# Sums of the even and odd experts read back inside the expert block; attention weights multiplied in the first choosing stage

### Which function is being tuned?

```python
x = L0_attn_x                                            # 2 x 1024 tokens, 256 wide
x = x + 0.5 * ffn0(layernorm(x));  x = x + attn0(layernorm(x));  x = x + 0.5 * ffn0(layernorm(x))
x = x + 0.5 * _L1_ffn_ref(_layernorm(x))                 # moe_a: 64 experts, top 6, and a shared expert
x = x + _L1_attn_ref(_layernorm(x))                      # latent attention (MLA), 16 heads
x = x + 0.5 * _L1_ffn_ref(_layernorm(x))                 # moe_b: the same experts again

# inside _L1_ffn_ref
scores = softmax(x @ gate_w.T); topk_w, topk_idx = top_k(scores, 6)
# each token goes to a slot of its experts (capacity 384 an expert)
eo = einsum('ecf,edf->ecd', silu(g) * u, w_down)         # g, u: the slots times w_gate, w_up
y = zeros_like(x).at[st].add(eo[se, pos_c] * weights)
return y + shared_swiglu(x)
```

### What does the change do?

The combining block is gone. Its loads, adds and stores stand at the end of the expert block, the sum of the even experts first, each sum with a wait on its own count of finished scatter-adds. The absorbed weights are loaded on the queue of the first choosing block, behind the loads of that block, and multiplied there behind the engines' other work; a wait for the shared expert's last accumulation comes before that on TensorE.

```diff
 def big_moe_stage(core, name, cleared, absorbed=None, final=False):
-    big_moe_route(core, name, cleared)
-    big_moe_experts(core, name)
-    big_moe_combine(core, name, absorbed, final)
+    big_moe_route(core, name, cleared, absorbed)
+    big_moe_experts(core, name, final)
...
 # big_moe_route
+        if absorbed:
+            absorbed.inputs(ctx, sem)
...
             shared.sync(sp)
+            if absorbed:
+                absorbed.sync(sp)
...
+            shared.tensor_end(pe)
+            if absorbed:
+                absorbed.tensor(pe)
...
+            if absorbed:
+                absorbed.scalar(act)
...
             dve.wait_ge(carried, 2 * GROUPS + 1)
+            if absorbed:
+                absorbed.vector(dve)
...
 # big_moe_experts
+        part = two("part", [P, TILES, D])
...
             over_steps(sp, step)
+            for i in range(2):
+                sp.wait_ge(added[i], 16 * CT * (E1 // 2))
+                for g in range(GROUPS):
+                    sp.dma_start(part[i][:, tiles(g), :], sum_views[i][:, tiles(g), :]).then_inc(part_in[i][g], 16)
+            if final:
+                out = io["out"].rearrange("(t p) d -> p t d", p=P)
+                for g in range(GROUPS):
+                    sp.wait_ge(summed, GROUPS + g + 1)
+                    sp.dma_start(out[:, tiles(g), :], X[:, tiles(g), :]).then_inc(stored, 16)
+                sp.wait_ge(stored, 16 * GROUPS)
...
             output(E1 - 1, 1, E1 // 2)
+            for i in range(2):
+                for g in range(GROUPS):
+                    dve.wait_ge(part_in[i][g], 16)
+                    if i:
+                        dve.wait_ge(summed, g + 1)
+                    dve.tensor_tensor(X[:, tiles(g), :], X[:, tiles(g), :], part[i][:, tiles(g), :], ALU.add
+                                      ).then_inc(summed, 1)
...
 # SharedExpert
+    def tensor_end(self, pe):
+        pe.wait_ge(self.hidden_done, self.NC * GROUPS + 1)
+        pe.wait_ge(self.added, GROUPS + 1)
...
-def big_moe_combine(core, name, absorbed, final):
...
```

More of the change, by code:

```diff
@@ L888, in big_moe_stage, with big_moe_route @@
 def big_moe_stage(core, name, cleared, absorbed=None, final=False):
-    big_moe_route(core, name, cleared)
-    big_moe_experts(core, name)
-    big_moe_combine(core, name, absorbed, final)
-def big_moe_route(core, name, cleared):
+    big_moe_route(core, name, cleared, absorbed)
+    big_moe_experts(core, name, final)
+def big_moe_route(core, name, cleared, absorbed):
     nc, io, X, B = core.nc, core.io, core.X, core.bank
@@ L1115, in _, with big_moe_experts @@
                 pool.wait_ge(scattered[par], 16 * GT * K1 * GROUPS // 2)
-def big_moe_experts(core, name):
-    nc, io, B = core.nc, core.io, core.bank
+def big_moe_experts(core, name, final):
+    nc, io, X, B = core.nc, core.io, core.X, core.bank
     W = 2 * FA + FBM
@@ L1175, in big_moe_experts @@
         added = [sem(f"added{i}") for i in range(2)]
+        part_in = [[sem(f"part_in{i}{g}") for g in range(GROUPS)] for i in range(2)]
+        summed = sem("summed")
+        stored = sem("stored")
         block = ctx.enter_context(nc.Block())
+        tiles = lambda g: slice(GT * g, GT * g + GT)
+        sum_views = [s.rearrange("(t p) d -> p t d", p=P) for s in core.sums[name]]
         x_view = core.slots_x.rearrange("(e p j) d -> p e (j d)", p=P, j=CT)
```

### What does the profiler show before the change?

How to read it: one execution, slowest core, us unless ns; L and a number is a source line. 1 busy time by engine, 2 the same in 40 slices (tenths; PEclk the granted TensorE clock), 3 DMA queues, 4 the chain that set the end, 5 groups by cost and what they waited for, 6 DMA issues and landing times. The chain is left out here.

```text
span 2830.9 us, 53406 instructions
## 1 busy us (share of the span) xinstructions
PE 2366.3 (84%) x17192; PEld 2042.6 (72%) x17192; DVE 1889.3 (67%) x3680; ACT 1592.6 (56%) x3017; POOL 1304.2 (46%) x1188
## 2 busy tenths in 40 slices
PE   6975659765899995469999999999999773999994
PEld 5863448643899994348887888888788542999993
DVE  5544546463688885458886886788588562788884
ACT  4332224242688884137775775677577351788883
POOL 0000001067588886035553554455355066688784
PEclk9995579877899997679999999999999887999997
DMA  8444100022688885265000000000000022788885
GB/s 319 172 76 80 37 8 1 18 81 101 185 207 202 204 207 140 68 230 206 0 0 1 0 0 1 1 0 1 1 0 0 18 91 90 210 209 201 200 208 152
DMA packets 197043, 277.90 MB, mean 98 GB/s; under 512 B 51456, under 2 KB 137280, under 8 KB 196800
## 3 DMA queue, kind: packets, MB, share of 16 engines
q1 hardware_dynamic: 132416, 225.37, 26.0%
q0 software_dynamic: 64512, 50.96, 9.4%
HBM read 157.42 MB, written 143.79 MB: 106 GB/s over the span
## 5 line engine op out<-in xcount | busy, mean ns | idle before, releaser
L2119 DVE TENSOR_REDUCE att_bias<-low 128x1 f32<-128x1024 f32 x256 | 312.2, 1220 | 179.7 <-PE low L1905 179.7
L2046 ACT CAST att_turned_hi<-high 128x512 fp32r<-128x512 f32 x512 | 275.5, 590 | 253.4 <-PE high L1915 245.8
L1350 POOL DMA_INDIRECT moe_a_sum<-moe_a_e_y,moe_a_e_row x192 | 310.9, 1619 | 84.6 <-issue 61.3
L1350 POOL DMA_INDIRECT moe_b_sum<-moe_b_e_y,moe_b_e_row x192 | 304.1, 1584 | 91.2 <-issue 67.3
L2160 DVE TENSOR_TENSOR att_turned_lo<-high,att_turned_hi 128x512 fp32r<-128x512 f32 x512 | 327.1, 680 | 1.7 <-ACT att_turned_hi L2046 1.7
L2089 POOL TENSOR_TENSOR att_raw<-att_raw,att_cos 128x512 f32<-128x512 f32 x64 | 82.4, 1287 | 483.2 <-ACT att_raw L2021 483.2
L2025 ACT ACTIVATE att_probs<-low,att_bias 128x1024 f32<-128x1024 f32 x256 | 288.9, 1129 | 17.4 <-DVE att_bias L2119 17.4
L1915 PE MATMUL high<-ident,att_probs 128*128 128x128 f32 x2048 | 266.9, 273 | 0.1
L1915 PEld LDWEIGHTS high<-ident,att_probs 128*128 128x128 f32 x2048 | 237.3, 141 | 38.3 <-issue 1.6
L1926 PE MATMUL high<-att_turned_hi,mla_latent 128*128 128x512 f32 x512 | 217.3, 424 | 1.1 <-DVE att_turned_lo L2160 1.1
L1905 PE MATMUL low<-mla_keys_hi,att_query_hi 128*128 128x512 f32 x512 | 206.9, 404 | 10.0 <-POOL att_query_lo L2093 5.3
(11 more groups left out here) (442 smaller groups left out, 6838.4 us busy)
## 6 DMA issues: line engine op xcount, KB each, us to landing
slots_x<-zero SPq DMA_DIRECT2D x128, 390.0 KB, 5.3
moe_a_e_x<-slots_x SPq DMA_DIRECT2D x64, 390.0 KB, 4.3
moe_b_e_x<-slots_x SPq DMA_DIRECT2D x64, 390.0 KB, 4.8
moe_a_e_w<-in_l_gate_up SPq DMA_DIRECT2D x64, 368.0 KB
moe_b_e_w<-in_l_gate_up SPq DMA_DIRECT2D x64, 368.0 KB
moe_a_e_rows<-in_l_down SPq DMA_DIRECT2D x64, 128.0 KB
moe_b_e_rows<-in_l_down SPq DMA_DIRECT2D x64, 128.0 KB
moe_a_e_rows<-in_l_down SPq DMA_DIRECT2D x128, 48.0 KB
```

The costliest lines, as they stand in the source:

```text
L1350: pool.indirect_dma_start(out=core.sums[name][par], out_offset=bass.IndirectOffsetOnAxis(ap=row[par][:, j:j + 1], axis=0), in_=y[par][:, j ...
L2046: act.copy(turned_hi[par][:, 4 * q:4 * q + 4, j * P:(j + 1) * P], B[4 + q][:, :].rearrange("p (c k) -> p c k", k=P)).then_inc(hi_done[q], 1)
L2119: dve.tensor_reduce(bias[:, j % 2:j % 2 + 1], core.scores[j % 2][:, :], AX, ALU.max, negate=True).then_inc(bias_done, 1)
```

### What were the times without the change?

| what | value |
|---|---|
| time, median of 3 runs (lowest to highest) | 2830.52 us (2827.97 to 2833.04) |
| the profiled execution: its own time, its span | 2832.66 us, 2830.9 us |
| granted TensorE clock, mean | 0.899 of full speed |
| busy: PE, DVE, ACT, POOL | 84%, 67%, 56%, 46% of the span |
| DMA | 277.90 MB, mean 98 GB/s |

### What was expected?

The prediction took chains of DMAs, for which every engine waits, to bound the kernel where the change acts. Savings of 40.5 us in moe_a and 10.7 us in moe_b, together 51, led from 2830.5 to 2779 us, range 2770 to 2790.

### Faster or slower?

The edit saved 1.5% of the run time.

| what | before | after |
|---|---|---|
| time, median of 3 runs | 2830.52 us | 2789.77 us (2788.46 to 2790.92) |
| ratio to before, 95% interval | | 0.9845 (0.9832 to 0.9859) |
| the profiled execution: its own time, its span | 2832.66 us, 2830.9 us | 2788.46 us, 2786.7 us |

A forecast was written before the change was run, and what follows sets the result against it.

The forecast's parts named there:

- the larger of the two savings: In moe_a, from the last scatter-add to attention: 54.1 us shortened, with attention from about 1126 us, saving 40.5 us.
- That the weights cost nothing in the choosing block: First choosing block: about 14 us of TensorE work and 3 us of copies hide in 33.7 us of TensorE idle time.
- The closed block: Behind moe_a's last scatter-add: odd sum's load starts at about 1114.5 us, where the kernel before requested sums from 1119.65.
- The step that failed: Behind moe_a's last scatter-add, issued by 1112.23 us: the odd load starts once its scatter-adds landed, say 1114.5 us.
- The next term: Reading the sums in moe_a: half of the bytes, already begun, need 9 us instead of 16.6, last arrival 1123.5 us.
- The strongest way to slower: Larger expert block slows its loop: 0.45 us more in each of 128 steps, 58 us, 2837 us; chance of slower 0.02.

### Why was the prediction right, and its saving 10 us too large?

The forecast was 2779 us in a range of 2770 to 2790; the median of 2789.77 us is inside by 0.2 us, and one of the three executions, 2790.92 us, is outside. The direction and the larger of the two savings were understood; that the time still fell into the range is partly luck, since one step of the sum was 3.4 us short in each of the two layers.

**The main cause: the loads of the absorbed weights left a path on which nothing else ran.** The forecast had the attention begin 1 us after the last add of the sums, where it was 27.6 us, and had the weights' loads, products and copies hide in the choosing block, where TensorE was idle for 33.7 us. That was right. With this part of the change alone the kernel took 2805.2 us, a ratio of 0.9897, 29 us of the 41 to 44 that the whole change saved, and the attention began 0.9 us after the last add. With only the loads moved and the products left in place the ratio was 0.9915, 24 us: most of the cost was the wait for the loads, and of the work behind it only 3.4 us of DVE passes stayed on the path.

**That the weights cost nothing in the choosing block: a small miss.** The loads were over before the scatters needed the queues, as forecast: the DMA engines moved 6 GB/s from 574 to 576 us and nothing to 578, and the first scatter is issued at 579.1. But the choosing block of `moe_a`, up to TensorE's first expert work, took 163.6 us instead of 161.3. With the weights put back behind the experts it took 161.4, and with only their loads in it 161.8. One issue of a scatter took 3.03 us instead of 0.97; the last section shows the row.

**The closed block was priced about right.** The forecast let the last scatter-adds land 2.3 us after the end of their last issue. With both sums read only when both were complete, that took 2.1 and 2.2 us; the kernel before asked for the sums 7.4 us after it. The 5.3 us between are the end of one block and the start of the next. No run here splits them further.

**The step that failed: the odd sum was to be requested 2.3 us after the last issue, and was requested 5.7 to 6.0 us after it.** The forecast took the landing time of scatter-adds beside which no sum is read and set the early read of the even sum beside them as if it were free. With both sums read only after both were complete, the request came at 2.1 and 2.2 us, so the number was right for a kernel without the early read. With 1 MB read early it came at 4.7 to 5.0 us, with 2 MB at 5.7 to 6.0 in two sets of runs, and at 6.1 and 6.3 with the weights put back behind the sums. The next term held: 9 us from this request to the last part, measured 8.5 to 9.0. So in the first profile the last part came 14.7 us after the last issue and not 11.3, in both layers (in the second 14.6 and 14.3), which is 6.8 of the 7 us by which these stretches fell short; in `moe_b` the last store also ended 5.1 us behind the last add and not 4.8 (3.8 and 1 us added for the stores). Whether 9 us would have done for a request at 2.3 us, with part of the even sum still to be read, no run shows.

The Trainium skill, in DMA: Bandwidth & Descriptors, section Queues, rings and completion order, says that each DMA engine takes turns between the queues and that a semaphore's increment lands only after every earlier write of that engine, whichever queue it came from. The dependence on what is read beside the scatter-adds agrees with it; which of the two holds them no run here tells apart.

**The early read is worth little, and why.** Held back until both sums are complete, it makes the stretch behind the last scatter-add's issue about 2 us longer in each layer (16.9 instead of 14.7 us to the last part). Four MB have to pass either way, and they pass near 300 GB/s. These two rows of busy time by stretch are of that kernel, from the request to the last part (the last two columns are the DMA engines' busy share and GB/s):

```profile
1116.20:1131.00 14.80, 0.00 (x0) 0.00 (x0) 8.58 (x7) 0.00 (x0) 0.00 (x0) 0.50 0.87 283
2771.00:2786.00 15.00, 0.00 (x0) 0.00 (x0) 8.99 (x8) 0.00 (x0) 0.00 (x0) 0.50 0.97 309
```

An early start takes bytes out of this stretch, and gives part of it back by making the second request late: in the changed kernel's `moe_a` the DMA engines moved 272 GB/s and more in each us from 1112 to 1116, then 161, 99 and 170 GB/s until the odd sum came, and 336 and more again from 1119 to 1124. By the whole times the gain is not clear of the spread: 2793.7 us against 2789.8 and 2790.9 us, with intervals that overlap.

**The two parts help each other.** With only the sums moved the kernel kept 0.9969, about 9 us, most of it in `moe_b`, where the time from the last scatter-add's issue to the end went from 28.0 to 21.0 us: in `moe_a` the time from that issue to the attention went from 54.1 to 51.2 us only. With only the weights moved it went to 25.6, with both to 16.9. As long as the weights' loads end the path, sums that arrive earlier bring almost nothing there.

**The strongest way to slower did not happen.** It was that the larger expert block slows its loop. From the first to the last transposition of the 64 experts of `moe_a` it was 365.8 us before and 364.2 us after; the larger block did not slow its loop.

The forecast of 2779 us was 10.8 us below the median. By the traces 7.3 us of that are saving that did not come: 7 us behind the last scatter-adds of the two layers and 2.3 us in the choosing block, less 2.4 us that went elsewhere and that no run explains; 0.3 us is rounding in the forecast's sum. The rest, 3.5 us, is between the medians (40.8 us apart) and the spans (44.2 us).

### What carries over to other kernels?

A stretch in which every engine waits for a load counts in full, however little the busy shares say of it: look for loads that depend on nothing there, and move the request to where some engine's chain is already the longest. When two parts of a change lie on one path, price them together, since the shorter chain shows only when the longer is gone. And when a bulk transfer is started early beside small ones that something waits for, charge it with their later landing.

### What did the runs show of the hardware?

The time to land of an indirect scatter-add depends on what else is transferred: counted from the start of its issue to the request that waits for it, 3.7 us with no sum read beside it, 6.3 and 6.6 us beside 1 MB of reading, 7.3 to 7.8 us beside 2 MB.

A DMA issue on GpSimd was slow beside a DVE pass. The timeline of the changed kernel's choosing block (start us, us):

```profile
693.43 0.97 POOL L1120 DMA_INDIRECT slots_x<-moe_a_r_out_rows,moe_a_r_slot_now  x1 [0.30 <-issue]
694.60 2.29 DVE L1770 TENSOR_TENSOR mla_q_weight<-mlab_weight,mla_q_weight 128x2048 fp32r<-128x2048 f32 x1 [10.59 <-ACT mla_q_weight L1763]
694.71 3.03 POOL L1120 DMA_INDIRECT slots_x<-moe_a_r_out_rows,moe_a_r_slot_now  x1 [0.30 <-issue]
696.81 1.22 DVE L1771 TENSOR_TENSOR mla_q_swapped<-mlab_swapped,mla_q_swapped 128x1024 fp32r<-128x1024 f32 x1
...
698.04 0.97 POOL L1120 DMA_INDIRECT slots_x<-moe_a_r_out_rows,moe_a_r_slot_now  x1 [0.30 <-issue]
```

The issue that begins 0.11 us after the start of the 2.29 us pass takes 3.03 us and ends 0.85 us after it. In the run with the weights alone the issue began 0.70 us into the same pass and took 2.44 us, ending 0.85 us after it too. All five kernels with the pass in this block have one such issue, of 3.02 to 3.04 us in four of them; in the three kernels that have it elsewhere none of the 96 issues took over 1.63 us. That it is this pass, and not the work around it, is read from the timing; no run took it alone away. The Trainium skill, in SBUF — State Buffer, section Who interferes with whom, has a DVE instruction with two inputs in SBUF contend with a GpSimd instruction that reads SBUF. The first pass agrees with it: both its inputs are in SBUF, and so are the rows' indices. The next pass has two inputs in SBUF as well, and the issue ended 0.29 us before that pass did; why it was not held until then is open.
